# Reordering the vector engine's work at the seam between image groups of a vision tower

### What does this kernel compute?

```python
G = jnp.hypot(dwconv(x, kx), dwconv(x, ky))           # (16, 3, 256, 256)
h = jnp.sum(G, axis=1)                                # tokens of 256 channels
h = concatenate([cls_tok, h])                         # 257 tokens per image
def attn(x):                                          # x = layernorm(h)
    idx = top_k(norm(x, axis=-1), 27)[1]              # needs the tokens' norms
    q = take(x, idx) @ Wq.T + bq                      # only selected tokens are queries
    ...
    return broadcast(mean(x)).at[idx].set(softmax(q k.T / 4) v @ out_w.T + out_b)
h = h + attn(layernorm(h))
def ffn(x):                                           # x = layernorm(h)
    y = bit_linear(x, w1)                             # 8-bit codes by the row's largest value
    y = silu(depthwise_conv1d(y, conv_w, conv_b))     # 1024 hidden channels
    return bit_linear(y, w2)                          # codes again: needs the row maxima of y
h = h + ffn(layernorm(h))
```

### What does the change do?

At the seam the row sums, the next group's edge rows and its back parts now come before the last image's hidden maxima (after a wait for the feed-forward's first products, whose input they overwrite); the front parts come while the maxima are transposed. The root of the variance is cut into independent pairs of small operations (`put` records one without a wait) and the eight code products are called between them as `aside`. ScalarE takes the absolute values of the next group's first pair after the hidden codes and ahead of the squares. In the last group the one-hots come ahead of the offsets that wait for the tokens' mean.

```diff
+    def put(self, ins):
+        self.n += 1
+        ins.then_inc(self.sem, 1)
...
-            def exact_root(step, val, o, n_root, ready=None):
+            def exact_root(step, val, o, n_root, ready=None, aside=lambda: None):
...
+                aside()
                 dve.wait_ge(root_seed, n_root)
-                step(v.reciprocal(hr, o))
-                step(v.tensor_scalar(hr, hr, 0.5, None, ALU.mult))
-                step(hi(sh, o))
-                step(tt(sl, o, sh, ALU.subtract))
...
+                step.put(v.reciprocal(rec, o))
+                step.put(hi(sh, o))
+                aside()
+                step.all()
+                step.put(tt(sl, o, sh, ALU.subtract))
+                step.put(tt(hh, sh, sh, ALU.mult))
+                aside()
+                step.all()
...
-            def ffn_quantize(step, gf, image_peaks, meanwhile_1, meanwhile_2):
+            def hidden_scales(step, gf, last_peak, meanwhile=lambda: None):
...
+            def hidden_tile(gf, t):
+                if t == 0:
+                    dve.wait_ge(row2_taken, gf * 3 + 3)
+                if t > 1:
+                    dve.wait_ge(fi_ready, gf * FT + t - 1)
...
             norm_mean(norm_step, ROW9, 0)
             next_parts(1)
+            front_parts(0)
             norm_variance(norm_step, ROW9, 1)
...
-                ffn_quantize(step, gl, [lambda b=b: hidden_maxima(gl, b) for b in range(GB)], between,
-                             lambda: norm_variance(norm_step, ROWS, g * 2 + 1))
-                norm_tokens(norm_step, g, ROWS, lambda: dve.wait_ge(o_psum, gl * 5 + 5))
+                for b in range(GB - 1):
+                    hidden_maxima(gl, b)
+                norm_mean(norm_step, ROWS, g)
+                if g < GROUPS - 1:
+                    dve.wait_ge(g_psum, (gl + 1) * (GB * FT))
+                    next_parts(g + 1)
+                hidden_scales(step, gl, hidden_maxima(gl, GB - 1),
+                              lambda: front_parts(0) if g < GROUPS - 1 else None)
+                norm_variance(norm_step, ROWS, g * 2 + 1)
+                tiles = iter(range(FT))
+                norm_tokens(norm_step, g, ROWS, lambda: dve.wait_ge(o_psum, gl * 5 + 5),
+                            lambda: hidden_tile(gl, next(tiles)))
...
+            slots_to_onehots(step, gl)
             last_offsets(gl)
-            slots_to_onehots(step, gl)
...
             norm_squares(lambda j: ln[0][:, j, :], d_ready, 0, ROW9)
             first_root(0, ROW9)
             next_rows_end(1)
+            gradient_sizes(1, 0)
             second_root(0, ROW9)
...
                 hidden_codes(gl)
+                if g < GROUPS - 1:
+                    gradient_sizes(g + 1, 0)
                 second_root(g, ROWS)
```

More of the change, by code:

```diff
@@ L127, in tower_kernel @@
     CARRIED_STEPS = 40
-    NORM_STEPS = 48
+    NORM_STEPS = 46
     G_STEPS = 46
@@ L626, in ordered_sum @@
                     for m in range(2):
-                        step(tt(b2[:, :, 4 * m:4 * m + 4], f[:, :, m, 0, :], f[:, :, m, 1, :], ALU.add))
+                        step.put(tt(b2[:, :, 4 * m:4 * m + 4], f[:, :, m, 0, :], f[:, :, m, 1, :], ALU.add))
+                    step.all()
                     step(tt(c2[:, :, 0:4], b2[:, :, 0:4], b2[:, :, 4:8], ALU.add))
@@ L637, in ordered_sum @@
                     ins.then_inc(ready, 1)
-            def exact_root(step, val, o, n_root, ready=None):
+            def exact_root(step, val, o, n_root, ready=None, aside=lambda: None):
                 rows = val.shape[1]
-                r, hr, sh, sl, t = (small[:, k, 0:rows] for k in range(8, 13))
+                r, rec, sh, sl, hh = (small[:, k, 0:rows] for k in range(8, 13))
+                ll, hl = small[:, 13, 0:rows], small[:, 14, 0:rows]
+                aside()
                 dve.wait_ge(root_seed, n_root)
-                step(v.reciprocal(hr, o))
-                step(v.tensor_scalar(hr, hr, 0.5, None, ALU.mult))
-                step(hi(sh, o))
-                step(tt(sl, o, sh, ALU.subtract))
[L648 to L654, removed]
+                step.put(v.reciprocal(rec, o))
[5 more added lines that the diff above has]
+                aside()
+                step.all()
+                step.put(tt(r, val, hh, ALU.subtract))
+                step.put(stt(hl, sh, 2.0, sl, ALU.mult, ALU.mult))
+                step.put(tt(ll, sl, sl, ALU.mult))
+                aside()
+                step.all()
+                step.put(tt(r, r, hl, ALU.subtract))
+                aside()
+                step.all()
+                step.put(tt(r, r, ll, ALU.subtract))
+                aside()
+                step.all()
+                step.put(stt(r, r, 0.5, rec, ALU.mult, ALU.mult))
+                aside()
+                step.all()
                 ins = tt(o, o, r, ALU.add)
@@ L679, in norm_variance, with norm_rows @@
                 v.tensor_scalar(var, var, 1.0 / D, EPS, ALU.mult, ALU.add).then_inc(root_in, 1)
-            def norm_rows(step, rows, n_root, before_y=None):
+            def norm_rows(step, rows, n_root, before_y=None, aside=lambda: None):
                 d, q, q16 = rows_of(rows)[0:3]
@@ L691, in rows_stt @@
                     step(ins)
[L693 to L698, removed]
+                exact_root(step, var, sd, n_root, aside=aside)
+                aside()
+                step.put(v.reciprocal(rsd, sd))
+                step.put(hi(sd1, sd, MASK_8))
+                step.all()
+                step.put(v.tensor_scalar(nrsd, rsd, -1.0, None, ALU.mult))
+                step.put(tt(sd3, sd, sd1, ALU.subtract))
+                step.all()
                 step(hi(sd2, sd3, MASK_8))
@@ L856, in next_parts @@
                     edge_row(gy_sum(0, f), f + 2).then_inc(carried, 1)
[L857 to L862, removed]
+                back_parts(0)
             def back_parts(i):
@@ L1002, in last_maxima @@
                 return tt(whole, whole, fmax_low, ALU.max)
-            def ffn_quantize(step, gf, image_peaks, meanwhile_1, meanwhile_2):
+            def hidden_scales(step, gf, last_peak, meanwhile=lambda: None):
                 am, sc, dq = small2[:, 0, :], small2[:, 1, :], small2[:, 2, :]
[L1007 to L1010, removed]
+                last_peak.then_inc(fmax_ready, 1)
+                meanwhile()
                 for k in range(3):
@@ L1022, in ffn_quantize @@
                 tt(onehot[:, :, :], ident.unsqueeze(1).to_broadcast([P, ROW9, P]), bc(sc, P), ALU.mult).then_inc(diag2_ready, 1)
-                meanwhile_2()
-                dve.wait_ge(row2_taken, gf * 3 + 3)
+            def hidden_tile(gf, t):
[3 more added lines that the diff above has]
+                    dve.wait_ge(fi_ready, gf * FT + t - 1)
                 f3 = f4.rearrange("p t j b r -> p t (j b r)")
[L1026 to L1029, removed]
+                tt(fi_tile(t), f3[:, t, :], s2B.rearrange("p j b r -> p (j b r)"), ALU.mult).then_inc(fi_ready, 1)
             def ffn_result(step, gf):
@@ L1164, in token_codes, with norm_tokens @@
                                     ALU.add, ALU.mult).then_inc(zi_ready, 1)
-            def norm_tokens(step, g, rows, before_y=None):
-                norm_rows(step, rows, g * 2 + 1, before_y)
+            def norm_tokens(step, g, rows, before_y=None, aside=lambda: None):
+                norm_rows(step, rows, g * 2 + 1, before_y, aside)
                 dve.wait_ge(e_ready, g + 1)
@@ L1293, in _ @@
             w.all()
-            ffn_quantize(step, gl, [lambda: last_maxima(gl)], lambda: None, lambda: None)
+            hidden_scales(step, gl, last_maxima(gl))
+            for t in range(FT):
+                hidden_tile(gl, t)
             ffn_result(step, gl)
@@ L1351, in next_rows_end, with gradient_sizes @@
                 negate(2)
-            def magnitude_rows(g, i, slot, before_root=None):
-                n2 = (g * PAIRS + i) * 2
-                F = range(2)
+            def gradient_sizes(g, i):
                 pairs_done = (g - 1) * PAIRS + i + 1
-                slot(-2)
-                slot(-1)
-                for f in F:
+                for f in range(2):
                     b = gy_sum(i, f)
@@ L1366, in magnitude_rows @@
                     s.activation(a, a, ACT.Abs).then_inc(mags, 1)
+            def magnitude_rows(g, i, slot, before_root=None):
+                n2 = (g * PAIRS + i) * 2
+                slot(-2)
+                slot(-1)
+                if i > 0:
+                    gradient_sizes(g, i)
                 def with_carry(k):
@@ L1864, in transposed @@
             def transposed(g, result_taken=None):
-                pe.wait_ge(e_ready, g + 1)
+                pe.wait_ge(y_ready, ROW9 + g * ROWS)
                 pe.wait_ge(clsT_taken, 2)
```

### What does the profiler show before the change?

One profiled execution on the slowest core, in us unless ns is written; L12 is line 12 of the kernel. 1 busy time (PEld: TensorE's weight loads), 2 busy tenths in 40 slices (PEclk: granted clock), 3 DMA queues, 4 the chain that ended last, 5 costly groups with the idle time before them and its releaser, 6 DMA issues.

```text
span 1445.4 us, 11062 instructions
## 1 busy us (share of the span) xinstructions
PE 805.6 (56%) x3316; PEld 636.9 (44%) x3316; DVE 1279.4 (89%) x1962; ACT 739.5 (51%) x1319; POOL 202.6 (14%) x244
## 2 busy tenths in 40 slices
PE   3573400257648764357648773356648774389664
PEld 1341200146437553245536563245536563267553
DVE  7999999899999989989999989989999998812586
ACT  2212324257486764257476765247476864233682
POOL 0011002003213113003223113003222110000000
PEclk8876755677779886577768885567768886587676
DMA  8001504319446518118455617208364410100001
GB/s 215 1 15 15 114 11 78 53 22 164 73 77 103 109 27 142 36 20 152 74 91 91 121 15 140 50 8 132 49 104 79 67 15 30 30 0 1 0 1 29
DMA packets 56367, 92.31 MB, mean 64 GB/s; under 512 B 8643, under 2 KB 37491, under 8 KB 55795
## 3 DMA queue, kind: packets, MB, share of 16 engines
q0 software_dynamic: 41664, 64.50, 27.3%
q1 hardware_dynamic: 14066, 26.31, 7.7%
q10 hardware_dynamic: 576, 0.79, 0.3%
HBM read 22.84 MB, written 4.25 MB: 19 GB/s over the span
## 4 chain that ended last, share of the span: by engine, by line
DVE 44%; PE 14%; DMA 10%; ACT 10%; issue 6%; POOL 0%; DVEq 0%; ACTq 0%
DVE arena L614 16%; DVE arena L617 14%; DMA arena<-nrows_mem 4%; DMA arena<-img 3%; PE psum L1809 2%; DVE arena L984 2%; ACT arena L1447 2%; PE psum L1824 2%; PE psum L1936 2%; DMA arena<-h 2%; DMA arena<-zT 2%; ACT arena L1307 2%; DVE red L630 1%; DVE arena L611 1%; DVE arena L1098 1%
## 5 line engine op out<-in xcount | busy, mean ns | idle before, releaser
L614 DVE TENSOR_TENSOR arena<-arena 128x768 f32<-128x768 f32 (+2 forms) x496 | 455.4, 968 | 13.0 <-ACT arena L1366 11.6
L617 DVE SCALAR_TENSOR_TENSOR arena<-arena 128x768 f32<-128x768 f32 (+2 forms) x224 | 201.5, 949 | 0.1
L1824 PE MATMUL psum<-zT,w1q 128*128 128x257 f32 x512 | 141.9, 417 | 11.0 <-ACT zT L1619 7.3
L1824 PEld LDWEIGHTS psum<-zT,w1q 128*128 128x128 f32 x512 | 107.6, 211 | 31.6 <-issue 8.8
L1809 PE MATMUL psum<-gpad,win 128*128 128x257 f32 x288 | 86.7, 445 | 35.3 <-ACT gpad L1461 35.2
L590 POOL DMA_DIRECT2D h<-others x60 | 51.5, 859 | 384.0 <-DVE others L617 304.8
L1399 ACT ACTIVATE arena<-arena 128x768 f32<-128x768 int16 x32 | 27.0, 844 | 136.3 <-DVE arena L617 135.9
L1809 PEld LDWEIGHTS psum<-gpad,win 128*128 128x128 f32 x288 | 63.6, 225 | 51.2 <-ACT gpad L1461 38.9
L984 DVE TENSOR_REDUCE arena<-arena 128x288 f32<-128x2304 f32 (+1 forms) x17 | 65.2, 3867 | 11.3 <-ACT arena L1448 11.1
L1307 ACT ACTIVATE arena<-arena 128x256 f32<-128x256 f32 x65 | 23.5, 410 | 95.3 <-DVE arena L617 67.0
L1809 PE MATMUL psum<-gpad,onehotT 128*128 128x257 f32 x216 | 56.5, 405 | 23.5 <-ACT gpad L1461 23.5
(11 more groups left out here) (259 smaller groups left out, 2118.0 us busy)
## 6 DMA issues: line engine op xcount, KB each, us to landing
arena<-img POOLq DMA_DIRECT2D x42, 384.0 KB, 7.6
arena<-nrows_mem POOLq DMA_DIRECT2D x42, 384.0 KB, 8.3
img<-x SPq DMA_DIRECT2D x84, 129.0 KB, 4.0
arena<-arena POOLq DMA_DIRECT2D x21, 384.0 KB, 8.4
h<-others POOLq DMA_DIRECT2D x60, 128.0 KB, 2.7
arena<-zT POOLq DMA_DIRECT2D x12, 384.0 KB, 8.6
out<-out SPq DMA_DIRECT2D x16, 256.0 KB
img<-x SPq DMA_DIRECT2D x48, 64.5 KB, 4.4
```

The lines of the kernel that those rows point to most:

```text
L614: return v.tensor_tensor(o, a, b, op)
L617: return v.scalar_tensor_tensor(out=o, in0=a, scalar=s, in1=b, op0=op0, op1=op1)
L1824: ins = mm(bank[:, 0:S], w1q[:, k, t * P:(t + 1) * P], zT[:, k, b, :], start=(k == 0), stop=(k == DT - 1))
```

### What were the times without the change?

| what | value |
|---|---|
| time, median of 3 runs | 1442.15 us (1441.89 to 1443.86) |
| profiled execution's span | 1445.4 us |
| DVE (VectorE) busy | 1279.4 us, 89% |
| PE (TensorE) busy | 805.6 us, 56% |
| ACT (ScalarE) busy | 739.5 us, 51% |
| DVE share of the chain that ended last | 44% |
| median from issue to landing of an accumulating DMA of the gradients | 7.6 to 8.4 us |

### Did it help?

Run time went down by 2.5%.

The changed kernel takes 1406.58 us (median of 4 runs, 1402.56 to 1409.71) against 1443.01 us for the kernel before (4 runs, 1441.89 to 1444.24): a ratio of 0.9746, 95% interval 0.9724 to 0.9768. Both profiles are of executions slower than these medians: the span after, 1407.3 us, is 1.8 us under the time of the same execution (1409.13), so the span before, 1445.4, stands for one of about 1447 us, and it is that rather than the instrumentation that sets it above the timed 1442 to 1444.

What follows compares the result with a forecast made beforehand. VectorE, busy 89% of the span, was taken as the bound, so its savings at the seams should reach the end: 7.3 + 1 + 5 + 6 + 2 - 3 = 18.3 us less, or 1424 us, range 1417 to 1433.

Steps and rivals of the forecast that it cites:

- The last group's swap: Last group: one-hots, 1.4 us by a row like them, leave the stretch behind the mean's 14.7 us wait; 2 us saved.
- The absolute values: First pair's waits at two groups, 3.2 us each at most, about 6 us; counted as 5 because one-hots come sooner.
- The SiLU wait: Three seams, 3.7 us each: all goes at two with gradients, about 7.3 us; about 1 us kept at the last.
- The small operations: Half the first root's 2.4 us latency hidden, 1.2 us at three seams; 0.7 us elsewhere at four; 6 us.
- The first seam: ScalarE waits for gradient sums, landing at about 265; four absolute values push the squares back by about 3 us, a loss.
- The way to a slower kernel: Sums landing late at every seam, ScalarE holding squares and token norms back some 9 us three times: 1450 us; slower, chance 0.04.

### Why the forecast of 18 us was half of what came

The kernel fell by 36.4 us, from 1443.01 to 1406.58 (ratio 0.9746, interval 0.9724 to 0.9768). The main cause is that VectorE, whose work sets the length of the seams (the stretches between two image groups, up to the choice of the top 27 tokens), lost waits there: it no longer waits for the last SiLU, for the next group's absolute values, or for one small operation after another. In the profiles this is 26.7 us of the 38.1 between the two spans (12.8 at the two seams with gradients, 4.9 at the seam before the last group, 9.0 in the hypotenuse stretches behind the seams). Another 10.2 us came in the last group, where a swap of two lines took a pause out of TensorE's work, and 1.0 at the first seam.

The direction was as forecast, and the waits that it named did go. What failed are steps of its sum. Term by term its forecast is 18.7 us (it counted 6.4 us of small operations as 6); of the 19.4 us that the profiles show beyond that, 8.5 lie in the last group, 4.0 in the hypotenuse stretches, 3.3 at the first seam and 3.7 at the three others. The largest is the last group's term, which left out TensorE's clock and part of its pause; the first seam is the one step whose mechanism was wrong.

**The last group's swap: forecast 2 us, measured 7.1.** This is the largest miss. The swap makes the one-hots (the matrices that pick the 27 selected tokens) before the tokens' mean is there. The forecast priced the one-hots' own 1.4 us, which left the path between the mean and the selected tokens' products. With that swap alone the old kernel fell from 1442.73 to 1436.08 us (7.1 us by the ratio, 0.9951, 0.9937 to 0.9964); with it alone undone the changed kernel rose by 4.9 us, by ratios whose intervals overlap. Two things were left out. TensorE stood still for 2.2 us, not 1.4, from the mean to its next product; and the products behind the pause ran at a granted clock of 0.50 instead of 1.00, 3.65 us instead of 1.95 for the first sixteen, which no term of the forecast held. Together the way from the mean to the copy of the selected tokens fell from 8.1 to 4.0 us. When the swap was undone and ten products that nobody reads kept TensorE at work in the pause, the next products ran at 1.00 although the one-hots came as late as before; so the pause caused that loss of clock. The Trainium skill, "TensorE: Matmul & The Clock Gate", Part 1, says that the full clock is granted for activity and withdrawn when it lacks; the trace agrees for these products (0.50 after 2.2 us of rest, 1.00 after work).

**What of the last group is not explained by the swap.** The attention scores of the first three images, the same 120 products, took 30.51 us before at a mean clock of 0.65, and 27.72 us after at 0.73. With the one-hots first in every case they took 22.09 us at 1.00, 24.68 at 0.82, 27.75 at 0.73 and 30.61 at 0.65 in four other kernels. The stretch from the mean to the first hidden maximum was between 90.7 and 100.3 us in five such profiles, and 107.4 and 104.1 us in two with the offsets first. So 4.0 us are certain, 1 to 3 more are what the swap gains on average by its timed runs, and the remaining 3 to 5 of this profile's 10.2 are put down to luck, to where the clock happened to be. What places the later falls was not found; the four runs of the changed kernel spread over 7.2 us, those of the old one over 2.4 beside them and 9.9 on another chip.

**The absolute values: forecast 5 us, measured 9.0.** ScalarE now takes the absolute values of the next group's gradients early, and VectorE's first maximum no longer waits for them. The forecast took the 3.2 us waits at two groups and cut them, because the one-hots might then wait for their slots (the positions of the top 27, which a DMA brings). They did not: 6.2 us passed from the top 27 to the one-hots, and in the last group, where the slots were waited for, they had come after 4.2 us. Instead a second wait shrank, that for the selected tokens from 1.9 to 0.65 us in each group, and one before the second pair's maxima from 0.6 to 0.2; the token codes' wait for their root grew by 1.0. For a group that is 3.2 + 1.2 + 0.4 - 1.0 = 3.8 us, and 1.3 in the first, where the first wait was 0.7 us. Doing the absolute values late again made the three stretches 7.4 us longer; the whole kernel rose by only 2.6 us, within the intervals, since the last group of that profile was 6.5 us shorter.

The second wait is TensorE's clock once more. VectorE waits there for two times sixteen of its products and a few more; the later sixteen, which make 0.8 of the 1.2 us, before and after in the second group:

```profile
628.41 2.76 PE L1936 MATMUL psum<-onehot,arena 128*128 128x128 f32 x16
...
616.20 1.95 PE L1967 MATMUL psum<-onehot,arena 128*128 128x128 f32 x16
```

They ran at a mean granted clock of 0.69 after TensorE had stood still for 10.7 us, and at 1.00 after 8.6 us. With the absolute values late again that pause was 10.7 us again, but the products took 2.40 us at 0.80. So the length of the pause is not all of it, and what else let the clock rise sooner was not separated.

**The SiLU wait: forecast 7.3 + 1 us, about 10 in the trace.** VectorE's wait for the last image's SiLU is filled with the row sums and gradient parts. With the sums and gradient parts behind the last maxima again, the waits came back (2.8, 3.1 and 3.3 us) and the seams grew by 7.9 us (the kernel took 1421.78 us, ratio 0.9837 instead of 0.9746). That was sized well. At the seam before the last group the transposes of the maxima now show 1.4 us of waiting; the forecast had allowed 2.7.

**The small operations: forecast 6 us, measured about 8.6.** The forecast let half of the first root's latency go and 0.7 us a seam elsewhere. From the code products to the normalized rows the seam fell by 1.8 us (13.87 to 12.06), not 1.2, since independent operations follow each other 0.08 us apart instead of 0.2 and only the last few remain in single file. Put in single file again, with every wait back, the kernel took 1417.49 us (ratio 0.9827 instead of 0.9746); its four seams were 12.4 us longer, of which some 3.8 were the edit's own surplus of waits. The Trainium skill, "VectorE: DVE Perf Modes", section "The DRAIN you can't avoid", says from a test with eight copies that chaining operations without semaphores saves nothing; for these eight-element operations the measurement decides against it.

**The first seam: forecast 3 us lost, measured 1.0 us gained.** This step failed outright. The forecast let the four absolute values (0.84 us each) run one after the other once the last gradient sum had landed, at about 265 us, and push ScalarE's squares of the normalized rows back by 3 us. The landing was right, the queue behind it was not. ScalarE's timeline of the changed kernel:

```profile
258.65 0.84 ACT L1383 ACTIVATE zT<-zT 128x768 f32<-128x768 f32 x1 [11.48 <-DMA zT<-img]
260.96 0.84 ACT L1383 ACTIVATE zT<-zT 128x768 f32<-128x768 f32 x1 [1.47 <-DMA zT<-img]
262.94 0.84 ACT L1387 ACTIVATE arena<-arena 128x768 f32<-128x768 f32 x1 [1.14 <-DMA arena<-nrows_mem]
264.82 0.84 ACT L1387 ACTIVATE arena<-arena 128x768 f32<-128x768 f32 x1 [1.03 <-DMA arena<-nrows_mem]
265.57 2.55 ACT L1331 ACTIVATE arena<-arena 128x256 f32<-128x256 f32 x8
```

Each runs as its own sum lands, about 2 us apart, so only the last stands before the squares. They began at 265.57 instead of 264.90 us, ran without gaps, and ended at the same time; VectorE waited 1.2 us for them instead of 0.5, so the push cost 0.7 us and not 3. Against that stand the shorter small operations of this seam (2.0 us), and in the next group a 0.7 us wait that is gone.

**The way to a slower kernel** that the forecast named, sums landing late at every seam so that ScalarE holds the token norms back by 9 us, did not occur. At the seam after the third group the four values ended at 891.6 us, and the squares began at 902.2 us, as soon as the rows were there.

### What carries over to other kernels?

A pause on an engine off the path is priced by what stops with it: look at what the engine does next, at which clock, and who waits for that, rather than at the length of the moved instruction. When a wait is removed, read the next two or three waits behind it as well, since they shrink or grow with it. And an in-order engine that waits for several transfers is late by the last one only, if the earlier ones are handled as they land.

### What did the runs show of the hardware?

In these traces small VectorE operations on 128x8 elements that wait for each other start 0.2 us apart; independent ones, issued without a wait between them, start 0.07 to 0.08 us apart, and a 1.35 us product follows at once. Ten 128x256 f32 products of TensorE took 4.48 us at full clock, 0.45 us each, and are 20 matmul records. The same 120 products of the scores took from 22.1 to 30.6 us as the mean granted clock was 1.00, 0.82, 0.73 or 0.65; in the five profiled kernels with one-hots first, where the work around them is in the same order, the clock still differed from profile to profile. Sixteen 128x128 f32 matmul records of TensorE took 1.95 us at 1.00 and 3.65 us when they came behind 2.2 us of rest, at 0.50; with products in that rest they took 1.95 us.
